# Where the attention sums are turned, and how many banks one row-maximum instruction reads

### What does this kernel compute?

```python
xn = layernorm(x)                                   # 8 x 1024 x 512, float32
q, k, v = xn @ wq, xn @ wk, xn @ wv                 # 32 heads of 16; 8 key and value heads, each for 4 query heads
q, k = rope(q), rope(k)
scores = einsum('bhqd,bhkd->bhqk', q, k) / 4        # causal: keys after the query are -inf
out = einsum('bhqk,bhkd->bhqd', softmax(scores), v)
s = out.reshape(b, 1024, 512) @ wo
y = xn @ (ffn_weight * scale_weight[:, None]) + bias
result = x + s * silu(y)
```

### What was edited?

Steps 0 to 14: ScalarE's copy of the sums is gone. VectorE transposes `o_ps` itself, at the place in its order where the last PV of the step stands in TensorE's (before: one slot later, from the copy), and the next step's first PV waits for that transposition. Steps 13 to 15: a row-maximum piece holds two 32-query blocks where it held one, each block in a bank of its own, the two banks adjacent (0 and 1, or 2 and 3), and one VectorE instruction reduces both. The 16 pieces of one block against the lower half become 8, the 11 pieces against the own half become 7. The order of the slots follows from the new sizes.

```diff
@@ -96,6 +96,11 @@
 EDGES = ((0, 4), (8, 1), (15, 1), (9, 1), (14, 1), (6, 2), (10, 1), (13, 1), (4, 2), (11, 1), (12, 1))
+
+PAIRED = 13
+EDGE_PAIRED = ((0, 4), (8, 2), (14, 2), (6, 2), (10, 2), (4, 2), (12, 2))
+
+
 def keys_of_block(block):
     if block < BLOCKS // 2:
...
@@ -108,8 +113,9 @@
     edges = [(block, count, max(keys_of_block(b)[1] for b in range(block, block + count)) + STRIP, s // KV * HALF, True)
-             for block, count in EDGES]
-    below = [(block, 1, BANK, 0, False) for block in range(BLOCKS)] if s >= KV else []
+             for block, count in (EDGES if s < PAIRED else EDGE_PAIRED)]
+    each = 1 if s < PAIRED else 2
+    below = [(block, each, BANK, 0, False) for block in range(0, BLOCKS, each)] if s >= KV else []
     return woven(below, edges) if below else edges
...
@@ -118,6 +124,10 @@
 UNITS = [units(s) for s in range(STEPS)]
+
+
+def in_two_banks(op):
+    return op[0] == "A" and columns_of_piece(UNITS[op[1]][op[2]]) > BANK
...
@@ -277,9 +287,11 @@
                 continue
             piece = o[1] if o[0] == "C" else o
             if piece not in BANK_OF:
-                b = min(range(BANKS + (ST_BANKS if o[:2] == ("A", 0) else 0)), key=lambda i: free[i])
-                now = max(now, min(free[b], now + 600))
-                BANK_OF[piece], BEFORE[piece], holds[b] = b, holds[b], piece
+                span = 2 if in_two_banks(o) else 1
+                b = min(range(0, BANKS + (ST_BANKS if o[:2] == ("A", 0) else 0), span), key=lambda i: max(free[i:i + span]))
+                now = max(now, min(max(free[b:b + span]), now + 600))
+                BANK_OF[piece], BEFORE[piece] = b, [held for held in holds[b:b + span] if held]
+                holds[b:b + span] = [piece] * span
             b = BANK_OF[piece]
             if o[0] == "C":
...
@@ -290,11 +302,11 @@
                     release.setdefault((z + 1, at), []).append(b)
             else:
                 vector = max(vector, now) + (columns_of_piece(UNITS[o[1]][o[2]]) if o[0] == "A" else 700)
-                free[b] = vector + 200
+                free[b:b + span] = [vector + 200] * span
 place_banks()
-BANK_OF["WF", NT - 2], BEFORE["WF", NT - 2] = BANKS, None
+BANK_OF["WF", NT - 2], BEFORE["WF", NT - 2] = BANKS, []
 JOB_END = {o[1]: z for z, ops in enumerate(SLOTS) for o in ops if o[0] == "C"}
...
@@ -335,7 +347,7 @@
 for s in range(STEPS - 1):
-    DVE_SIDE[O_SLOT[s] + 1] += [("DT", s), ("R", s)]
+    DVE_SIDE[O_SLOT[s] + 1].append(("R", s))
     POOL_SIDE[O_SLOT[s] + MUL_SLOT].append(("MUL", s))
     if s % 2:
         DVE_SIDE[O_SLOT[s] + BT_SLOT].append(("BT", s // 2))
...
@@ -478,6 +488,13 @@
                 eng.wait_ge(act_read, ACT_JOBS.index(piece) + 1)
             else:
                 eng.wait_ge(dve_read, DVE_JOBS.index(piece) + 1)
+
+        def wait_banks_read(piece):
+
+            turn = [SA_AT.get(held, -1) for held in BEFORE[piece]]
+            for held in BEFORE[piece]:
+                if SA_AT.get(held, -1) in (-1, max(turn)):
+                    wait_read(nc.tensor, held)
         def bank_of(piece):
             b = BANK_OF[piece]
...
@@ -860,7 +875,7 @@
                         if n >= QBUF:
                             pe.wait_ge(q_cleared[n % QBUF], 16 * (n // QBUF))
                     for i in range(count):
-                        to = bank_of(op)[:, i * width:(i + 1) * width]
+                        to = pp[:, bank + i, 0:width] if in_two_banks(op) else bank_of(op)[:, i * width:(i + 1) * width]
                         start, own, last = keys_of_block(block + i) if edge else (0, width, None)
...
@@ -932,7 +947,7 @@
                     wait_read(pe, ("V", s // KV))
                     if s:
-                        pe.wait_ge(o_copied, s)
+                        pe.wait_ge(o_turned, s)
                 if z in DIAGONAL:
                     pe.wait_ge(masked, DIAGONAL[z] + 1)
...
@@ -982,10 +997,13 @@
                 got = bank_of(op)
                 if kind == "A":
                     block, count, width, _, edge = UNITS[n][op[2]]
+                    if in_two_banks(op):
+                        scored = pp[:, BANK_OF[op]:BANK_OF[op] + 2, 0:width]
+                    else:
+                        scored = got[:, 0:count * width].rearrange("p (b k) -> p b k", b=count)
                     dve.wait_ge(sa_full, before + 1)
-                    nc.vector.tensor_reduce(mp[:, n % 2, 0 if edge else 1, block:block + count],
-                                            got[:, 0:count * width].rearrange("p (b k) -> p b k", b=count), AX.X,
+                    nc.vector.tensor_reduce(mp[:, n % 2, 0 if edge else 1, block:block + count], scored, AX.X,
                                             ALU.max, negate=True).then_inc(sa_free, 1)
                     if n >= KV and op[2] == len(UNITS[n]) - 1:
                         dve.wait_ge(sa_free, before + 1)
...
@@ -1041,13 +1059,8 @@
                         dve.wait_ge(divided, n - 1)
-                    if n == STEPS - 1:
-                        dve.wait_ge(pv_done, GROUPS[name[2]][2] + 1)
-                        sums = sums_of(name[2])[:, cols]
-                    else:
-                        dve.wait_ge(o_copied, n + 1)
-                        sums = o_sb[:, n % 2, cols]
-                    nc.vector.transpose(o_t[:, n % 2, cols], sums).then_inc(o_turned, 1)
+                    dve.wait_ge(pv_done, (GROUPS[name[2]][2] if n == STEPS - 1 else FIRST[n + 1] - 1) + 1)
+                    nc.vector.transpose(o_t[:, n % 2, cols], sums_of(group(name))[:, cols]).then_inc(o_turned, 1)
                 elif kind == "R":
                     cols = columns_of(name)
                     if n:
...
@@ -1098,10 +1111,14 @@
             def run(ops, between):
                 between = list(between)
-                for op in [op for op in ops if op in SA_AT]:
-                    taken(op)
-                    if between:
-                        side(between.pop(0))
+                for op in ops:
+                    if op in SA_AT:
+                        taken(op)
+                        if between:
+                            side(between.pop(0))
+                    elif op[0] == "PV" and op[1] + 1 in FIRST[1:STEPS]:
+
+                        side(("DT", FIRST.index(op[1] + 1) - 1))
                 for name in between:
                     side(name)
...
@@ -1190,13 +1207,6 @@
                     wait_read(act, ("F", n))
                     nc.scalar.activation(gate[:, n, :], y_f[:, n % 2, :], ACT.Tanh, scale=0.5).then_inc(tanh_done, 1)
-            def copy_sums(s):
-
-                act.wait_ge(pv_done, FIRST[s + 1])
-                if s >= 2:
-                    act.wait_ge(o_turned, s - 1)
-                nc.scalar.copy(o_sb[:, s % 2, :], o_ps[:, :]).then_inc(o_copied, 1)
-
             for name in [("T", 0), ("T", 1), ("T", 3), ("PART", 1, 0), ("STORE", 1, 0), ("PART", 0, 0), ("PART", 0, 1),
                          ("PART", 1, 1), ("STORE", 1, 1), ("QLOAD", 0, (0,)), ("EVAC", ("E", 0, 1)), ("STORE", 1, 2),
...
@@ -1215,8 +1225,6 @@
                     act.wait_ge(pv_done, z - PBUF + 1)
                 for h in range(R):
-                    if h == R - 1 and z in O_SLOT[:STEPS - 1]:
-                        copy_sums(O_SLOT.index(z))
                     unit = R * z + h
                     act.wait_ge(st_full, unit + 1)
```

More of the change, by code:

```diff
@@ L270, in place_banks @@
             b = min(range(BANKS), key=lambda i: free[i])
-            BANK_OF["last sums"], BEFORE["last sums"], free[b] = b, holds[b], 2e9
+            BANK_OF["last sums"], BEFORE["last sums"], free[b] = b, holds[b:b + 1], 2e9
         for i, o in enumerate(ops):
@@ L413, in build @@
         m_rows = sb("m_rows", [P, P], BF16)
-        o_sb = sb("o_sb", [P, 2, HALF])
         r_sum = sb("r_sum", [P, HALF // 32])
@@ L457, in build @@
         pv_done = sem("pv_done")
-        o_copied = sem("o_copied")
         o_turned = sem("o_turned")
@@ L775, in chunk @@
                 times = whole if job in WHOLE_TILE else strips
-                if c == FIRST_CHUNK[job] and BEFORE[job]:
-                    wait_read(pe, BEFORE[job])
+                if c == FIRST_CHUNK[job]:
+                    wait_banks_read(job)
                 start, stop = c == FIRST_CHUNK[job], c == LAST_CHUNK[job]
@@ L842, in small @@
                 bank = BANK_OF[op]
-                if BEFORE[op]:
-                    wait_read(pe, BEFORE[op])
+                wait_banks_read(op)
                 if kind == "A":
@@ L943, in weigh @@
                     if z == FIRST[s]:
-                        wait_read(pe, BEFORE["last sums"])
+                        wait_banks_read("last sums")
                     for g, (a, b, last) in enumerate(GROUPS):
```

### What does the profiler show before the change?

How to read it: one execution, slowest core, us unless ns; L and a number is a source line. 1 busy time by engine, 2 the same in 40 slices (tenths; PEclk the granted TensorE clock), 3 DMA queues, 4 the chain that set the end, 5 groups by cost and what they waited for, 6 DMA issues and landing times.

```text
span 321.7 us, 13847 instructions; the slowest of 8 cores (316.6 to 321.7 us)
## 1 busy us (share of the span) xinstructions
PE 302.5 (94%) x6063; PEld 180.6 (56%) x6063; DVE 244.1 (76%) x457; ACT 196.0 (61%) x434; POOL 127.2 (40%) x200
## 2 busy tenths in 40 slices
PE   7899898899998999999989999999999999999993
PEld 6866334566555875665446455565565546644560
DVE  4678877557996869899998868869989999821145
ACT  2114034555676658557685765767879787898940
POOL 5302978247575796441222123224122121313243
PEclk9999999999999999999999999999999999999999
DMA  7985693741223331720202003003020200000003
GB/s 174 316 277 139 152 202 64 206 109 38 51 39 93 92 94 40 194 72 21 68 4 55 2 8 114 5 28 94 4 54 3 47 13 4 4 2 2 2 2 133
DMA packets 17506, 24.28 MB, mean 75 GB/s; under 512 B 5294, under 2 KB 11302, under 8 KB 17318
## 3 DMA queue, kind: packets, MB, share of 16 engines
q1 hardware_dynamic: 16486, 22.22, 26.6%
q10 hardware_dynamic: 960, 1.18, 1.2%
HBM read 17.16 MB, written 6.03 MB: 72 GB/s over the span
## 4 chain that ended last, share of the span: by engine, by line
PE 76%; DVE 6%; DMA 6%; ACT 5%; issue 3%; SPq 2%; POOL 1%; DVEq 0%; ACTq 0%
PE st L923 18%; PE pp L765 18%; PE o_ps L956 16%; PE pp L872 13%; PE pp L771 4%; DVE mp L987 4%; ACT probs L1223 4%; DMA w_qk<-wqk 2%; DMA q_parts<-parts 2%; PE pp L881 2%; PE pp L812 1%; PE pp L900 1%; SPq L666 1%; DMA q_stack<-q_parts 1%; DMA q_stack<-m_rows 1%
## 5 line engine op out<-in xcount | busy, mean ns | idle before, releaser
L1223 ACT ACTIVATE probs<-st 128x512 f32<-128x512 f32 (+3 forms) x384 | 168.0, 495 | 75.4 <-PE st L923 73.6
L987 DVE TENSOR_REDUCE mp<-pp 128x1 f32<-128x512 f32 (+10 forms) x297 | 172.4, 624 | 29.4 <-PE pp L881 18.8
L923 PE MATMUL st<-q_stack,k_stack 99*32 99x512 bf16 (+14 forms) x1536 | 132.1, 312 | 4.2 <-ACT probs L1223 2.3
L872 PE MATMUL pp<-k_stack,q_stack 96*32 96x512 bf16 (+15 forms) x1432 | 113.9, 312 | 2.0 <-DVE mp L987 1.6
L1308 POOL TENSOR_SCALAR_AFFINE_SELECT probs<-probs 128x512 f32<-128x512 f32 x64 | 41.1, 642 | 106.0 <-ACT probs L1223 105.6
L923 PEld LDWEIGHTS st<-q_stack,k_stack 99*32 99x32 bf16 x1536 | 56.3, 96 | 42.9 <-ACT probs L1223 20.3
L956 PE MATMUL o_ps<-probs,v_ones 128*32 128x512 f32 (+3 forms) x704 | 77.4, 483 | 1.0 <-issue 1.0
L872 PEld LDWEIGHTS pp<-k_stack,q_stack 96*32 96x32 bf16 x1432 | 51.5, 95 | 40.5 <-issue 18.2
L881 PE MATMUL pp<-k_stack,q_stack 128*32 128x32 bf16 (+1 forms) x980 | 48.3, 186 | 1.3 <-issue 1.3
L881 PEld LDWEIGHTS pp<-k_stack,q_stack 128*32 128x32 bf16 x980 | 34.0, 97 | 15.6 <-issue 11.3
L765 PE MATMUL pp<-w_f,xn_T 128*32 128x512 f32 x256 | 32.9, 594 | 0.2 <-DVE mp L987 0.2
(11 more groups left out here) (89 smaller groups left out, 263.3 us busy)
## 6 DMA issues: line engine op xcount, KB each, us to landing
q_stack<-q_parts SPq DMA_DIRECT2D x15, 192.0 KB, 3.6
q_parts<-parts SPq DMA_DIRECT2D x9, 256.0 KB, 3.1
x_t<-x SPq DMA_DIRECT2D x8, 256.0 KB, 6.4
out<-x_t SPq DMA_DIRECT2D x8, 256.0 KB, 2.1
q_stack<-q_parts SPq DMA_DIRECT2D x15, 128.0 KB, 3.5
w_qk<-wqk SPq DMA_DIRECT2D x5, 256.0 KB, 9.5
cos_sin<-rope_q SPq DMA_DIRECT2D x2, 512.0 KB, 7.4
w_f<-wf SPq DMA_DIRECT2D x1, 1024.0 KB, 12.0
```

The lines of the kernel that those rows point to most:

```text
L872: mm = nc.tensor.matmul(to[rows, 0:own], q_stack[0:DATA_ROWS, n % QBUF, mine], k_stack[0:DATA_ROWS, first // HALF, g, start:start + own], ...
L923: mm = nc.tensor.matmul(st[rows, unit % ST_BANKS, a[j]:b[j]], k_stack[0:ROWS, kt // HT, s % KV, keys_of_strip(kt, j)], q_stack[0:ROWS, s % ...
L987: nc.vector.tensor_reduce(mp[:, n % 2, 0 if edge else 1, block:block + count], got[:, 0:count * width].rearrange("p (b k) -> p b k", b=cou ...
L1223: nc.scalar.activation(probs[:, z % PBUF, h, 0:n], st[:, unit % ST_BANKS, 0:n], ACT.Exp).then_inc(exp_done, 1)
```

### How fast was the old version?

| | |
|---|---|
| time, two runs | 324.54 and 341.68 us (median 333.11) |
| time of the profiled execution | 323.62 us |
| span of its slowest core (all: 316.6 to 321.7) | 321.7 us |
| PE busy | 302.5 us (94%) |
| DVE busy | 244.1 us (76%) |
| ACT busy | 196.0 us (61%) |
| POOL busy | 127.2 us (40%) |
| chain that ended last, by engine | PE 76%, DVE 6%, DMA 6%, ACT 5%, issue 3% |
| granted TensorE clock, all slices | 9 tenths or more |

### Faster or slower?

Run time stayed within half a per cent, up by 0.42%.

The changed kernel took 325.71 us (median of 35 runs), the kernel before 323.97 us (median of 34 in the same comparison). The ratio is 1.0042, 95% interval 1.0023 to 1.0060: about 1.4 us slower. (Medians are over all runs; ratios leave out disturbed ones on both sides, so the two need not agree to a tenth.)

A forecast was written before the change was run, and what follows sets the result against it. TensorE was taken to set the time, with VectorE close behind. Copies 2.2 us gained, 1 us taken back for waits, pairs 1 us gained: about 2 us off 323.62, so 321.5 us, range 316.5 to 328.

The forecast's parts named there:

- The pairs: Steps 13 to 15: fewer VectorE reductions, against a coarser buffer of two banks released together; 1 us gained net.
- The saving on VectorE: Twelve instructions fewer in each of steps 13 to 15, less padding, free about 1.6 us a step, 4.8 us.
- The copies: 15 ScalarE copies before exponentials at step edges, 8.8 us; 0.15 us each reaches TensorE, about 2.2 us gained.
- The waits at the edges: VectorE's transpositions come earlier and may wait for the last PV, up to 0.3 us each; 1 us taken back.
- The strongest way to the other side: First PV waits 0.5 us at 15 edges, pairs stall TensorE 0.2 us 20 times: about 331 us; over 2% slower: 0.09.
- the unlikely branch: Pairs on four banks stall TensorE another 0.2 us some 20 times; chance of slower by over 2%, 0.09.

### Why was the prediction wrong?

The change has two parts. The turning: VectorE transposes the attention sums straight from their PSUM bank at the end of steps 0 to 14 of attention's 16, where ScalarE copied them out first; the next step's first PV (probabilities times values) waits for it. The pairs: for steps 13 to 15 one VectorE instruction reduces row maxima from two of the four `pp` banks at once. The forecast was 321.5 us, 2 us faster by a sum of three terms. The measured kernel is 1.4 us slower (325.71 against 323.97 us).

**The pairs: the step that failed.** The prediction saw that two banks released together are a coarser buffer than four single ones, and still counted 1 us gained. VectorE's load was not what ended TensorE's waits. With four banks, two taken at a time, TensorE can fill one pair while VectorE reads the other, 1.2 us, and then stops; with single banks it got one back every 0.60 us. Its waits for these banks went from 2.0 to 7.2 us from 228 to 272 us, and steps 11 to 13, in which these maxima are taken, from 53.94 to 57.67 us. This is the main cause of the measured outcome: with the pairs left out and the turning kept the kernel took 321.88 us (ratio 0.9933), and with the pairs' two banks handed over and read one by one, in the same order of TensorE's work, it took 322.48 us (ratio 0.9965) and steps 11 to 13 54.88 us, although VectorE then has 1.3 us more to do. By the ratios with and without them (1.0042 and 0.9933) the term should have been a loss of about 3.5 us.

The saving on VectorE was mis-sized too. The prediction took about 150 ns off for each instruction less, 4.8 us in all. The durations bear that out (1216 ns against 2 x 678), but they overlap: back to back, two single reads of 512 columns hold VectorE for 2 x 0.598 us and the pair for 1.141, 0.055 us less. Between the kernel that reads bank by bank and the changed one VectorE's busy time fell by 1.3 us, from 243.6 to 242.3.

The Trainium skill, page "VectorE: DVE Perf Modes", section "The TRN2 errata — SBUF-src ops pay a fixed extra latency per instruction", puts the fixed part of a VectorE instruction that reads PSUM at 120 cycles, 125 ns at its 0.96 GHz, and advises tiles of at least 512 elements. The durations agree roughly with that size (140 ns less for two full reads merged); the time that VectorE gets back, 0.055 us, is under half of it, and the merged read held banks that TensorE wanted. The skill's page "PSUM — Partial Sum Buffer", section "Summary: rules for kernel authors", says to evacuate PSUM promptly. Splitting the pairs gave each bank back sooner, and the 2.8 us that it won agree.

**The copies: a gain, as forecast, and a larger one.** The prediction took 2.2 us for the copies that leave ScalarE and gave 1 us back for waits, 1.2 net. The turning alone measured 2.2 us (ratio 0.9933, 0.9903 to 0.9964), which is both terms together; nothing shows that it equals the first of them alone by more than chance. How it comes about at an edge between two steps was only half seen. Of the 4 or 8 slots of a step (one for each tile of 128 keys, measured from exponential to exponential), the one in which the copy stood gets 0.3 to 0.7 us shorter at 12 of the 15 edges, but the slot after it mostly longer by much the same: 2.39 to 1.97 us and 2.46 to 2.94 at the edge from step 12 to 13, as TensorE sets the pace there. What stays of the gain is mainly in two places: step 8 took 20.35 us for 21.09, and step 12 17.53 for 18.00. From the first exponential to the end the profiled executions show 0.75 us (265.81 to 265.06), less than their cores differ among themselves (4.2 and 3.1 us); where the rest of the gain lies stays open.

**The waits at the edges: of another kind.** The prediction had the transposition wait for the last PV, up to 0.3 us each, and took 1 us back. With the turning alone VectorE waited so only at the last two edges (0.8 and 12.7 us), where it has nothing else to do. At the other 13 the transposition began 0.3 to 1.3 us after that PV had ended, behind row maxima in VectorE's queue, and it was TensorE that waited: the first PV of the new step follows the end of the transposition by 0.07 us at three of 15 edges (into steps 11, 12 and 13), and has 0.38 us or more to spare at the others. Whether this cost the 1 us no run shows. Behind paired reads the one into step 13 comes later: the slot takes 3.61 us with both parts, 2.94 with the turning alone. The prediction treated the two parts as separate; they share VectorE's queue.

**The order of other steps: not in the prediction at all.** Fewer and larger pieces in steps 13 to 15 shift the even spread of all maxima, so the maxima of step 4 are sent one slot later than before. Steps 2 and 3 took 26.22 us against 24.55; with the earlier maxima held in their old slots they took 24.62. But with the new order kept, and each paired read cut to half its columns or the pairs read bank by bank, they took 24.99 and 25.11: the order costs about 0.5 us there, and the rest is how transfers fell in the one profiled execution. They fall badly in one queue. Before, SyncE issued the load of step 4's maxima at 95.73 us, ahead of four stores of keys; now it stands behind those and a store of queries. The chain of core 0 of the changed kernel, in order of time:

```profile
97.39 1.05 ACT parts L1199
98.44 1.84 SPq L642
100.28 0.04 issue
100.32 0.81 SPq L683
...
102.66 0.04 issue
102.70 1.85 DMA q_stack<-m_rows
104.55 0.02 issue
104.57 0.28 DVE m_rows L1018
```

The store (line 642) waits for ScalarE's parts, the maxima's loads (line 683) wait behind the store, and VectorE waits 2.0 us for them. On the eight cores this slot took 2.37 to 4.00 us, by when the transfers landed, where before it took 2.61 to 2.89. Step 8 went the other way, 21.09 to 19.74 us: with the pairs and their shift alone 20.45, with the turning alone 20.35, so each gives about half.

**The strongest way to the other side** was about 331 us, with pairs stalling TensorE 0.2 us some 20 times and the first PV waiting 0.5 us at each of 15 edges. (These prices, 4 and 7.5 us on top of the forecast, add up to 333.) The first, 4 us, is close to the 3.7 us measured in steps 11 to 13; what was overpriced was the wait at the edges, where the turning in fact gained. The mechanism that decided the case was in the prediction as the unlikely branch. The rows read beforehand pointed to it, though only the runs show it: from 250 to 270 us VectorE was busy 19.39 of 20 us and TensorE's single waits for it were 0.4 us at most, so four single banks were just enough.

### What carries over to other kernels?

Merging reads saves part of an instruction's fixed time, but also doubles what is held until the read ends: where producer and consumer are both nearly full and the buffers are few, compare the longest hold with what the remaining buffers cover before counting the saving. A copy that only frees a bank can go if its reader can take its place, but then look at what stands ahead of that reader in its queue at that moment. And where a static list spreads work by size, changing late pieces moves early ones: compare the time of each step, not only of those that were edited.

### What was not expected of the hardware?

- The durations of VectorE's instructions overlap. A reduction of 512 columns from PSUM lasts 678 ns, and the next starts 598 ns after it; one of 2 x 512 lasts 1216 ns, and the next starts after 1141. What merging saves is read from the starts.
- A 128 x 512 transposition takes 704 ns from PSUM and 700 ns from SBUF.
- The slots repeat from core to core within a few hundredths of a microsecond in one execution (slot 74 at 3.60 to 3.61 us on all eight cores), apart from those that wait for a transfer. So one profile resolves 0.1 us in a stretch, while the total needs a dozen runs for 1 us.
